# Wide attention: value products of four key tiles in every second query tile, in place of two in each

### Which function is being tuned?

```python
sim = jnp.einsum('bihd,bjhd->bhij', q, k) * scale
attn = jax.nn.softmax(sim, axis=-1)
o = jnp.einsum('bhij,bjhd->bihd', attn, v)
y = _layernorm(o.reshape(b, s, V_DIM) @ W_out + b_out, ln_gamma, ln_beta)
```

### What was edited?

The call order on TensorE alone is altered. In tiles with even T no value products are issued; in tiles with odd T those of four key tiles are, at the place where two stood, between `scores(T + 1, 1)` and `turn(T, 1)`. As k is 2 (T % 4), the key tiles are 0 to 3 at T % 4 = 1 and 4 to 7 at T % 4 = 3. No instruction is added or taken away. The first group's tiles (T below 4) have nothing to attend in either kernel.

```diff
                 if T + 1 < tiles:
                     scores(T + 1, 1)
-                attend(last_half, k)
-                attend(last_half, k + 1)
+                if T % 2:
+                    for part in range(k - 2, k + 2):
+                        attend(last_half, part)
                 turn(T, 1)
```

### What does the profiler show before the change?

How to read it: one execution, slowest core, us unless ns; L and a number is a source line. 1 busy time by engine, 2 the same in 40 slices (tenths; PEclk the granted TensorE clock), 3 DMA queues, 4 the chain that set the end, 5 groups by cost and what they waited for, 6 DMA issues and landing times. The chain is left out here.

```text
span 1020.2 us, 17909 instructions; the slowest of 8 cores (1004.8 to 1020.2 us)
## 1 busy us (share of the span) xinstructions
PE 776.9 (76%) x7135; PEld 452.7 (44%) x7135; DVE 641.6 (63%) x1320; ACT 471.8 (46%) x872; POOL 109.0 (11%) x106
## 2 busy tenths in 40 slices
PE   3745495899999835999628598998988956758968
PEld 1623343555555414888411123343444545523437
DVE  5889656566666436788539987787731047347428
ACT  3433142566666522222530158677789812123432
POOL 0000031011111222230010000000000003000004
PEclk9857687699999975899755789999999986579979
DMA  2000010000000004000374000000000001054000
GB/s 62 1 0 1 29 31 1 1 2 1 2 2 1 1 0 133 1 2 1 71 189 74 1 1 1 2 3 1 2 3 2 3 23 64 19 137 143 2 1 6
DMA packets 21008, 25.93 MB, mean 25 GB/s; under 512 B 3243, under 2 KB 16573, under 8 KB 20798
## 3 DMA queue, kind: packets, MB, share of 16 engines
q1 hardware_dynamic: 20926, 24.79, 8.8%
HBM read 18.76 MB, written 5.24 MB: 24 GB/s over the span
## 5 line engine op out<-in xcount | busy, mean ns | idle before, releaser
L2656 DVE TENSOR_REDUCE blm_tops<-psum 128x16 f32<-128x1024 f32 x128 | 150.9, 1220 | 30.5 <-PE psum L2421 30.2
L2576 ACT ACTIVATE blm_e<-psum 128x512 f32<-128x512 f32 x256 | 137.1, 624 | 19.5 <-PE psum L2447 19.2
L2421 PE MATMUL psum<-blk_k_stack,blk_q_stack 128*128 128x512 bf16 x256 | 90.6, 447 | 32.1 <-DMA blk_k_stack<-rows_blk 13.3
L1085 ACT ACTIVATE wide_e<-psum,wide_minus_top 128x1024 f32<-128x1024 f32 x64 | 71.7, 1120 | 68.7 <-DVE wide_minus_top L1180 68.7
L1180 DVE TENSOR_REDUCE wide_minus_top<-psum 128x1 f32<-128x1024 f32 x64 | 75.4, 1220 | 25.0 <-PE psum L994 25.0
L1185 DVE COPY wide_et<-psum 128x512 f32<-128x512 f32 x64 | 44.2, 691 | 45.9 <-PE psum L1011 45.6
L2462 PE MATMUL psum<-blm_e,blk_v 128*32 128x256 f32 x1024 | 69.4, 389 | 0.8 <-ACT blm_e L2576 0.4
L1027 PE MATMUL psum<-wide_et,wide_v 128*64 128x512 f32 x256 | 63.8, 624 | 1.2 <-ACT wide_outs L1100 0.8
L2447 PE MATMUL psum<-blk_q_stack,blk_k_stack 64*128 64x256 bf16 x512 | 54.4, 276 | 8.3 <-ACT blk_ut L2597 6.4
L266 PE MATMUL psum<-identity,x_norm 128*128 128x128 f32 x50 | 14.5, 438 | 60.5 <-DVE x_norm L204 60.5
L1011 PEld LDWEIGHTS psum<-identity,wide_e 64*128 64x128 f32 x1024 | 42.7, 147 | 32.9 <-issue 30.0
(11 more groups left out here) (385 smaller groups left out, 1534.7 us busy)
## 6 DMA issues: line engine op xcount, KB each, us to landing
moe_w<-in_l1f_weights_dram SPq DMA_DIRECT2D x4, 774.0 KB, 10.0
moe_w<-in_l3f_weights_dram SPq DMA_DIRECT2D x4, 768.0 KB, 7.3
rows_blk<-blk_ut SPq DMA_DIRECT2D x4, 384.0 KB, 3.0
blk_l2a_consts<-in_l2a_consts_dram SPq DMA_DIRECT2D x1, 1089.0 KB, 5.0
rows_blk<-blk_ut SPq DMA_DIRECT2D x4, 256.0 KB, 3.2
blk_q_stack<-rows_blk SPq DMA_DIRECT2D x8, 128.0 KB, 3.2
blk_k_stack<-rows_blk SPq DMA_DIRECT2D x8, 128.0 KB, 3.4
rot_k_stack<-rows_rot SPq DMA_DIRECT2D x8, 128.0 KB, 3.0
```

The costliest lines, as they stand in the source:

```text
L1085: act.activation(e[h][:, :, :], score_ps(T, h), ACT.Exp, bias=minus_top[:, T, h:h + 1], accum_out=l[:, T, h:h + 1]).then_inc(exp_ready, 1)
L2421: mm = pe.matmul(out[:, h, :], q_stack[:, h, gp, t * P:(t + 1) * P], k_stack[:, gp, lo:lo + BANK], start=True, stop=True)
L2576: act.activation(out, shared("exp", n, x, h), ACT.Exp, scale=SCALE).then_inc(exp_done, 1)
L2656: dve.tensor_reduce(tops[:, 2 * p:2 * p + 2, t, lo // BLK:(lo + BANK) // BLK], src.rearrange("p h (b j) -> p h b j", j=BLK), AX.X, ALU.max ...
```

### How long did it take before?

| | |
|---|---|
| median of 3 runs | 1025.57 us (1024.94 to 1030.09) |
| the profiled execution: span of the slowest core | 1020.2 us (cores 1004.8 to 1020.2) |
| PE busy in the span | 776.9 us (76%) |
| DVE busy | 641.6 us (63%) |
| ACT busy | 471.8 us (46%) |
| mean granted TensorE clock, die 0 / die 1 | 0.852 / 0.852 |
| the tiles' loop of the stage in the profile | about 168.5 to 372 us |

### Did it help?

The edit cost 3.0% of the run time.

| | before | after |
|---|---|---|
| median | 1025.26 us, 6 runs | 1061.94 us, 6 runs (1047.35 to 1095.23) |
| ratio | | 1.0296, 95% interval 1.0236 to 1.0357 |
| span of core 0 in the profiled execution | 1016.5 us | 1031.5 us |
| the loop, first to last exponential, core 0 / core 4 / core 6 | 182.1 / 179.9 / 182.1 us | 209.8 / 209.0 / 209.8 us |

The ratio leaves out the executions in which one die ran at a lower clock, which the median of six still holds; in the profiled one this shows on cores 2 and 3, so what follows is read from core 0. By the ratio the change costs 0.0296 x 1025.3 = 30 us, or 1056 us. The loop of the changed stage alone grew by 27.6 to 29.6 us on the six other cores. With the products and projections behind the loop, up to ScalarE's last copy of a projection, the stage grew by 30.3 to 33.5 us there (core 0: 201.8 to 232.6 us), so the whole loss lies in this stage.

What follows compares the result with a forecast made beforehand. Where the change acts, a chain through three engines, not any engine's total work, sets the time. 26.2 us more less 1.5 given back is +24.7, 1050.3 us; 2 us for the clock makes 1052, range 1044 to 1068.

Steps and rivals of the forecast that it cites:

- The chain and its lack of slack: A three-engine chain sets the 5.28 us tile; TensorE has almost no slack ahead of ScalarE's copy of turned tile (T, 1).
- the time stays at 1025.5 us: In the loop, longer products and freed even tiles hide each other's delay in chain slack; within 0.5% had chance 0.04.
- 14 x 1.87 = 26.2 us more: In 14 odd tiles with products, turn(T, 1), copy, second exponential and next scores slip 1.87 us: 26.2 us more.
- call it 1.5: 14 even tiles give back 0.05 us each, 0.7 us, the four-tile group's first perhaps more; taken as 1.5 us.
- the doubled load of the odd tiles holds it up: Odd tiles' doubled TensorE load keeps the clock up; a clock falling in even tiles throughout would add 10 to 20 us.
- prolongs that low stretch; I estimate 2 us: Taking products out of the fifth tile lengthens the opening tiles' low-clock stretch (0.50 against 1.00), adding 2 us.

### Why the direction was right, and what was mis-sized

The main cause of the loss is that moving a pair of key tiles' products out of a tile where TensorE had room for them into one where it had none lengthens the second and barely shortens the first; about 19 of the 30 us are this. About 11 more are TensorE's clock, which falls in the tiles left without products. With the even tiles filled by products that nobody uses, everything else as in the change, the clock of the loop was 0.99 in place of 0.91 and the kernel was only 1.84% (1.48 to 2.21%) slower than before, in place of 2.96% (2.36 to 3.57%).

- **The chain and its lack of slack: right in the main.** The prediction held that ScalarE's copy of the second head's turned tile has no slack behind TensorE's products, since it starts 0.05 us after the exponential ahead of it is read out. After the change it waits 1.76 us for the transposes in an odd tile, and the second exponential and the next scores slip with it. One link was not named: by the program the second exponential also waits for these transposes itself, so it would slip with them even without the copy ahead of it. No slack came to light that could hide the delay: the rival, "the time stays at 1025.5 us", is excluded by the interval of 2.4 to 3.6%.
- **"14 x 1.87 = 26.2 us more": the wrong size.** Two errors. Four key tiles' products delay the turn by 3.59 us and two by 1.87 us, so the second two cost 1.72 us, not another 1.87; odd tiles with T % 4 = 1 went from 5.26 to 6.98 us. And in the last tile of a group the copy of the finished products stands in ScalarE's order ahead of the copy of the turned tile, which already held it back about 0.3 us: that tile went from 7.02 to 8.46 us, 1.44 more. Only the very last of these seven costs the full 1.72 us (with the even tiles filled, 4.70 us in place of 2.98 from the last exponential to that copy). Together 8 x 1.72 + 6 x 1.44 = 22.4 us. The two lines of the kernel before, core 6, that show the hidden slack (the transposes there end at 283.38, by a row that starts at 282.67 and lasts 0.71):

```profile
283.28 0.58 ACT L1094 COPY wide_u<-psum 128x512 f32<-128x512 f32 x1
...
283.75 0.60 ACT L1090 COPY wide_et<-psum 128x512 f32<-128x512 f32 x1
```

- **"call it 1.5" given back: too little.** Where an emptied tile kept the full clock it took 5.11 us, against 5.41 (the group's first) and 5.26 us (its third; seen where T % 4 = 2 alone was emptied, on two of the eight cores), so 7 x (0.30 + 0.15) = 3.2 us. The prediction's 0.05 us took the copy to wait for the end of the read-out. It does not: in an emptied tile of the changed kernel it starts at 286.59, 1.10 us behind the start of its exponential, while the read-out lasts until 286.69; in the kernel before it was 1.25 us (271.63 to 272.88). The sum at full clock should have been 22.4 - 3.2 = 19.2 us, not 24.7. The run with the even tiles filled bears this way of counting out: between the first and the last exponential, where 6 of the 7 last tiles of a group count, it gives 7 x 1.72 + 6 x 1.44 - 6 x 0.14 = 19.8 us, and the loop grew by 19.6.
- **"the doubled load of the odd tiles holds it up": the step that failed.** The clock fell in the tiles without products (0.71 in a tile of 5.78 us), and in four of six groups the next tile with products began with it low (8.82 to 9.13 us in place of 8.46). In the loop the order at full clock makes 7 x 1.72 + 6 x 1.44 - 6 x 0.45 = 18.0 us of the 27.8 measured on core 0; 9.8 us are left for the clock. Another 1.3 us came behind the last exponential, where the last products took 6.00 us up to their copy in place of 4.70 with the clock held up. The prediction had 2 us for all of it; it gave 10 to 20 us for this case and thought it unlikely. The Trainium skill, "TensorE: Matmul & The Clock Gate", section "What's actually happening", tells of a clock gate that goes by how busy TensorE has recently been, with the two levels 1.2 and 2.4 GHz; the trace agrees: the transposes of a turn take 0.71 us in busy tiles and 1.06 us in the slow stretches (granted 0.50 from 180 to 185 us).
- **"prolongs that low stretch; I estimate 2 us": it cost nothing.** The low stretch did reach one tile further: before, the fifth tile's products (3.08 us, against 1.94 in later tiles) still ran in part at the low clock and those of the sixth did not; after, the fifth has none, and the sixth's took 3.71 us against 3.65 later. But the first six tiles took 37.4 us before and 36.8 us after on core 0, as the fifth tile has no products now.

The total, 26.7 forecast and 30 measured, lies close by luck: the order's cost was put 5.5 us too high and the clock's 9 us too low, and the two misses partly cancel. What was measured is accounted for on core 0: 27.8 us in the loop and 3.1 us behind it, against 30 us (24 to 37) by the ratio.

What depends on where in the odd tile the products stand? With them behind the turn, the clean odd tile took 6.22 us instead of 6.98: that copy's wait was gone, but TensorE itself was then the limit, busy from the products through to the scores. The kernel stayed 3.15% slower (2.65 to 3.66%). So the place explains part of a tile, and the uneven split the rest. And the two halves of the change, each alone, cost 1.4% and 1.6%: it is no interaction of the two.

### What carries over to other kernels?

Where a filler's work hides beside a chain of other engines, its even spread is what makes it free: compare its duration with the room in each single tile (here products of 1.87 us, with about 0.15 us to spare), because a tile with double the work is lengthened by it and a tile without gives almost nothing back. Then look at what the emptied tiles do to the clock: here the next products began at the lower clock and put off the transposes by 4.26 us in place of 3.59, and the fallen clock cost half as much again as the order itself. When the delay of a copy or turn is added up, check every tile of the period for a hidden wait that already holds it back, and look behind the loop as well.

### What did the runs show of the hardware?

Adding matmuls whose result is thrown away made a kernel faster: 1.84% above the kernel before with them, 2.96% without, with the loop's granted clock at 0.99 and 0.91. Between 197 and 360 us TensorE was never idle for longer than 2.1 us at a stretch in the changed kernel on core 0, and its clock still fell in many of the tiles without products. In the same kernel some of these tiles kept the full clock (5.11 us) and others did not (5.78 to 6.30 us on core 0); on all eight cores the emptied tile with T % 4 = 2 was a slow one in every group (5.55 us or more), the one with T % 4 = 0 in some only. Nothing here shows what decides between the two.
